# Three further matmuls of 512 columns per group in the build of a count matrix, written to a PSUM bank that nobody reads

**Trace summary.** How to read it: one execution, slowest core, us unless ns; L and a number is a source line. 1 busy time by engine, 2 the same in 40 slices (tenths; PEclk the granted TensorE clock), 3 DMA queues, 4 the chain that set the end, 5 groups by cost and what they waited for, 6 DMA issues and landing times.

```text
span 2626.9 us, 72957 instructions
## 1 busy us (share of the span) xinstructions
PE 2352.3 (90%) x30307; PEld 1820.1 (69%) x30307; DVE 1713.9 (65%) x3020; ACT 759.6 (29%) x1777; POOL 705.0 (27%) x736
## 2 busy tenths in 40 slices
PE   5499899876988888899999999879999999999997
PEld 3388544446877777444455554579999899999996
DVE  8998656888999997876000002287666677676774
ACT  2355484005777775433221111110000000000000
POOL 3100000000000000000000000077777777777775
PEclk9555699996888888899999999989999999999998
DMA  5200001572000000110000000022222222222221
GB/s 153 57 0 0 16 1 53 185 153 35 4 4 3 3 3 12 35 39 23 1 1 0 1 1 1 30 53 60 61 59 62 63 61 63 60 65 60 65 59 49
DMA packets 98609, 108.59 MB, mean 41 GB/s; under 512 B 37503, under 2 KB 71460, under 8 KB 98136
## 3 DMA queue, kind: packets, MB, share of 16 engines
q1 hardware_dynamic: 74173, 54.13, 8.2%
q0 software_dynamic: 24224, 51.30, 7.5%
HBM read 99.60 MB, written 8.14 MB: 41 GB/s over the span
## 4 chain that ended last, share of the span: by engine, by line
PE 58%; POOL 13%; DVE 12%; issue 9%; DMA 3%; SPq 1%; ACT 1%; DVEq 1%; another core or an unknown queue 1%; POOLq 0%; ACTq 0%
PE quick_ps L1618 23%; POOL quick_big L580 13%; PE quick_ps L1715 7%; PE quick_ps L1816 6%; PE quick_ps L1681 5%; PE quick_ps L1693 4%; PE quick_ps L1862 3%; PE quick_ps L1851 3%; PE quick_ps L1562 2%; PE quick_ps L1559 1%; SPq L396 1%; PE quick_ps L1596 1%; DMA quick_big<-quick_low 1%; DVE quick_hot_high L781 1%; DVE quick_hot_high L938 1%
## 5 line engine op out<-in xcount | busy, mean ns | idle before, releaser
L580 POOL DMA_INDIRECT quick_big<-quick_table,quick_idx x707 | 677.7, 959 | 1852.8 <-DMA quick_table<-quick_T 1633.4
L1618 PE MATMUL quick_ps<-quick_A,quick_T 128*128 128x512 fp8e4 (+1 forms) x2625 | 539.4, 355 | 10.5 <-DVE quick_T L809 10.5
L1816 PE MATMUL quick_ps<-quick_T,quick_A 128*128 128x128 bf16 x7575 | 475.0, 220 | 7.6 <-DVEq L1101 7.6
L1816 PEld LDWEIGHTS quick_ps<-quick_T,quick_A 128*128 128x128 bf16 x7575 | 451.9, 98 | 11.3 <-DVEq L1101 7.8
L1078 DVE TENSOR_TENSOR quick_A<-quick_ps,quick_node_id 128x640 bf16<-128x640 f32 x505 | 378.6, 817 | 30.9 <-PE quick_ps L1810 28.1
L1618 PEld LDWEIGHTS quick_ps<-quick_A,quick_T 128*128 128x128 bf16 x2625 | 217.8, 98 | 235.5 <-issue 16.8
L1851 PE MATMUL quick_ps<-quick_big 128*128 128x128 f32 x1616 | 228.6, 285 | 30.0 <-DVE quick_big L1122 29.5
L1122 DVE TENSOR_TENSOR quick_big<-quick_big,quick_ps 128x512 f32<-128x512 f32 x202 | 138.9, 687 | 165.2 <-PE quick_ps L1851 157.0
L1851 PEld LDWEIGHTS quick_ps<-quick_big 128*128 128x128 f32 x1616 | 197.1, 192 | 40.0 <-DVE quick_big L1122 38.5
L1715 PE MATMUL quick_ps<-quick_big,quick_T 128*128 128x128 f32 x1250 | 212.4, 318 | 0.4 <-issue 0.4
L1681 PE MATMUL quick_ps<-quick_hot_high,quick_hot_low 64*128 64x25 bf16 x9600 | 157.8, 173 | 59.3 <-DVE quick_hot_high L938 34.7
(11 more groups left out here) (221 smaller groups left out, 2516.3 us busy)
## 6 DMA issues: line engine op xcount, KB each, us to landing
quick_big<-quick_low SPq DMA_DIRECT2D x101, 256.0 KB, 3.9
quick_big<-quick_table,quick_idx POOLq DMA_INDIRECT x707
quick_big<-in_edge_attr_dram SPq DMA_DIRECT2D x50, 128.0 KB
quick_big<-in_edge_attr_dram SPq DMA_DIRECT2D x100, 64.0 KB
quick_wlist<-quick_big SPq DMA_DIRECT2D x1, 2080.0 KB, 7.5
quick_T<-quick_wlist SPq DMA_DIRECT2D x1, 2080.0 KB, 15.1
quick_table<-quick_T SPq DMA_DIRECT2D x6, 256.0 KB, 2.3
out_dram<-quick_X SPq DMA_DIRECT2D x6, 256.0 KB
```

Of the source, the lines that this page charges most:

```text
L580: pool.indirect_dma_start(out=out_of(r, t), out_offset=None, in_=table[:, :], in_offset=bass.IndirectOffsetOnAxis(ap=idx[:, r, t:t + 1], a ...
L1618: ins = mm(p_bank(k)[:, 0:wide_n], parts[:, j, part, :], A8[:, j, c * P:c * P + wide_n], start=(j == 0 and part == 0), stop=(j == NT - 1 a ...
L1816: ins = mm(ps[:, 6, 0:P], hot_src[:, r, j, :], T3[:, j, k, :], start=(j == 0 and k == 0), stop=(j == NT - 1 and k == 2))
```

**Old kernel.**

| | before |
|---|---|
| median of 3 runs | 2628.97 us (2627.33 to 2630.78) |
| the profiled execution, its own time | 2630.01 us |
| the profiled execution, its span | 2626.9 us |
| mean granted clock of TensorE over the span | 0.915 |
| busy share of the span, TensorE matmul (PE) | 90% |
| busy share of the span, TensorE weight load (PEld) | 69% |
| busy share of the span, VectorE (DVE) | 65% |
| busy share of the span, ScalarE (ACT) | 29% |

**Reference program.**

```python
x = _layernorm(x + _L0_gnn_ref(x, edge_index, ...))     # two GCN convolutions
x = _layernorm(x + _L1_gnn_ref(x, src, dst, edge_weight, ...))
x = _layernorm(x + _L2_gnn_ref(x, edge_index, edge_attr_16, ...))   # five layers
x = _layernorm(x + _L3_gnn_ref(x, edge_index, edge_attr_16, ...))

def _gcn_conv(h, row, col, norm, W, b, n_nodes):
    m = norm[:, None] * (h @ W)[row]
    return jax.ops.segment_sum(m, col, num_segments=n_nodes) + b
```

**Patch.** In `pair_batch`, behind each batch of eight counting matmuls, TensorE does further matmuls: one behind the first batch of a group and two behind the second, three for a group. Each has the 128 x 128 bf16 identity as weights and streams 512 bf16 columns of a constant table that lies in SBUF (the pair numbers that VectorE compares with). They all write PSUM bank 3, which nobody reads while the matrix is built. They wait for nothing, and they raise no semaphore: the batch before them has told the other engines of its end by then. The counting itself is as before.

```diff
@@ -183,6 +183,7 @@
         iota_pair16 = big[:, 8724:8724 + CG * NT].bitcast(BF16).rearrange("p (j c) -> p j c", c=CG)
+        busy_row = big[:, 8724:8724 + 256].bitcast(BF16)
         low_odd = big[:, 9200:9200 + CG * P // 2].bitcast(BF16).rearrange("p (l c) -> p l c", c=CG)
@@ -1693,6 +1694,8 @@
                         ins = mm(ps[:, 4 + 2 * r + h, c * 2 * NT:(c + 1) * 2 * NT], pair_low[r][:, :, h * CB + c],
                                  pair_high[r][:, :, h * CB + c], start=True, stop=True)
                     ins.then_inc(pair_used, 1)
+                    for _ in range(1 + h):
+                        mm(ps[:, 3, :], ident_b[:, :], busy_row, start=True, stop=True)
 
             with pe.Fori(0, NGRP // 2) as i:
```

**Outcome.** Change in run time: +3.5%.

The changed kernel takes 2719.87 us (median of 6 runs, 2718.41 to 2733.89) against 2629.75 us for the kernel before beside it (6 runs): 1.0347 times as long, with a 95% interval of 1.0331 to 1.0363. It is slower by 90 us.

The account below looks back on a forecast made before the run. It took half-clock TensorE to bound the count-matrix build; with the clock raised, VectorE would: 100 x (1.89 - 1.73) = 16 us saved, less some 3 us, so 2629 - 13 = 2616 us, range 2609 to 2752.

Parts of the forecast that it names:

- TensorE's matmuls fill most of a group, at half clock, and VectorE alone could go at 1.70 to 1.75 us: Count-matrix build: TensorE at 1.2 GHz sets the pace, its run 1.80 of a group's 1.89 us; VectorE alone would be faster.
- The denser stream is somewhat likelier than not to lift the clock: Count-matrix build: three added 512-column matmuls per group raise TensorE's clock from 0.50; chance of a faster kernel 0.55.
- If the clock rises, a counting matmul comes every 56 ns: Count-matrix build at 2.4 GHz: TensorE needs 1.55 us per group, so VectorE's 1.70 to 1.75 us sets the pace.
- the forecast gain of 13 us: Count-matrix build, clock raised: 16 us saved over 100 groups, less some 3 us for first groups at low clock.
- If it stays low, a group is 1.80 + 3 x 0.43 = 3.09 us and the kernel 2749 us: Count-matrix build, the opposing case: clock stays at 1.2 GHz, 100 groups lose 120 us; chance of slower 0.40.

**Why the prediction was wrong.**

The main cause of the 90 us: the change puts 300 matmuls of 512 columns on TensorE, which had only 0.35 us to spare in a group of 1.89 us, and TensorE's clock stayed at 1.2 GHz, where each takes 0.427 us. That is 128 us of added work. About 35 us of it filled waits that TensorE had had (a group took 1.89 us, of which the sixteen counting matmuls filled 1.54 us), and the rest, 93 us, came on top: a group went from 1.89 to 2.82 us. The first convolution behind the build starts 90.7 us later, and the span grew by 89.3 us. Nothing came back: the clock did not rise, and where it was made to, the counting that it was to speed up went no faster.

The prediction held 2616 us to be likeliest, by four steps.

- *TensorE's matmuls fill most of a group, at half clock, and VectorE alone could go at 1.70 to 1.75 us.* The figure for VectorE was right: in the kernel whose counting columns lie side by side, at the high clock, a group took 1.69 us and VectorE never waited. That TensorE alone set the pace was not: VectorE refilled each of the two buffers only behind TensorE's use of it, and use and refill together took 3.77 us for two groups, which is the 1.89 us. That the low clock was what slowed the counting was wrong, as below.
- *The denser stream is somewhat likelier than not to lift the clock.* It did not, and the bet on it turned the forecast the wrong way. The granted clock was 0.50 through the whole build, 282 us, in which TensorE had no gap. It was not the data: with dense real numbers in the added matmuls the clock was 0.50 too, and the kernel took 2724.98 us. With eight wide matmuls in a group in place of three the clock rose 8 to 10 us into the build. Three could hold it: with sixteen wide matmuls that ran straight into the build, the same three in a group kept 1.00 to its end. Where TensorE stood idle for 1.7 us between those sixteen and the build, the clock was back at 0.50 within 2 us of the first counting matmul, with none in a group and, in two kernels that read the counting operands differently, with three as well; so no run tells whether counting alone would keep it. Nor do three always fail to raise it: with the counting columns side by side the clock rose again from 0.50 after some 3 us, with the weights side by side after some 60 us. The Trainium skill (TensorE: Matmul & The Clock Gate, "What's actually happening") says that the default is the throttled state and that activity releases it. The kernel with eight wide matmuls agrees, with 0.50 up to 116 us and 1.00 from 118 us; the changed kernel was at 0.50 for all of its 282 busy us.
- *If the clock rises, a counting matmul comes every 56 ns.* This step is the deeper miss, for it was wrong whatever the clock did. With the clock lifted and held, sixteen counting matmuls still took 1.58 us, about 98 ns each, against 1.54 us at 1.2 GHz; the group took 2.22 us and the kernel 2660.67 us, 1.0141 times the kernel before (1.0101 to 1.0181). So the forecast gain of 13 us did not exist on either side of the clock. The 56 ns had been read from matmuls of the last layer, whose operands lie side by side. The counting reads its 50 columns at every sixteenth bf16 element, 32 bytes apart. With the columns read side by side a counting matmul took 59 ns at the high clock and 62 ns at the low one; with the weights alone read so, 90 and 93 ns. So it was the columns' stride and not the clock that made the 98 ns, and in none of these kernels did the clock give a counting matmul more than 3 ns. The Trainium skill (SBUF — State Buffer, "Door 1: The DMA port swizzle") says that SBUF is read in lines of 16 bytes and that each access which crosses to a new line pays. The kernel with its columns side by side agrees, 59 against 98 ns; for the weights, which had the same stride, the difference was only 8 ns.
- *If it stays low, a group is 1.80 + 3 x 0.43 = 3.09 us and the kernel 2749 us.* The mechanism was the right one and the term of the sum too large: 1.80 us is the length of a run of sixteen matmuls with the last one's way through the array (a single counting matmul lasts 0.28 us). From start to start sixteen take 1.54 to 1.56 us; with 3 x 0.427 that is the 2.82 us measured, and the kernel took 2720 us in place of 2749.

The trace of the kernel before had a warning. Its wide matmuls take 0.216 us / 512 = 0.42 ns for a column at 2.4 GHz, so about 42 ns for 50 columns at 1.2 GHz, but a counting matmul came every 98 ns or so (a run of sixteen lasts 1.76 us, the last one 0.28 us of it: 1.48 / 15). What takes more than twice its columns' need at the low clock is held by something else, and whether a higher clock moves that has to be measured. Here it did not.

What stays open: where between three and eight wide matmuls in a group the clock begins to rise was not tried, nor what holds a counting matmul at about 60 ns once its columns lie side by side, nor a kernel that counts rightly in that way, for which VectorE would have to write in another order. By the 62 ns at the low clock, sixteen would take 0.99 us and VectorE's 1.70 us would set the pace with no added work; that would save 100 x (1.89 - 1.70) = 19 us, an estimate.

**What to carry to other kernels.**

Before you pay for a higher clock, compare the pace of the matmul in question, from start to start, with its columns at the clock that it has; if it is slower than that, time the same matmul at either clock, and look at how its operands are read: here the clock gave nothing, and columns side by side took the pace from 98 to 62 ns at the low clock. Work that is added to the engine which sets the pace costs its full length less the waits that it fills, and it is worth that only if something else on the path is shown to get faster by more. For a run of pipelined matmuls take the distance between starts, not the length of the run, which holds the last one's way through the array.

**What the runs showed of the hardware that was not expected.**

- A matmul of 50 columns with operands 32 bytes apart took about 98 ns at 1.2 and at 2.4 GHz, while one of 512 columns side by side went from 0.427 to 0.216 us. With its 50 columns side by side it took 62 ns at 1.2 and 59 ns at 2.4 GHz.
- The stride of the columns cost far more than that of the weights: 98 to 59 ns without the one, 98 to 90 ns without the other, at 2.4 GHz.
- The same mix held a clock that it did not raise: three wide matmuls in a group kept 1.00 for 220 us after a lift that ran straight into the build, and stood at 0.50 for 282 us without one. With the weights side by side, where a group is a little shorter (2.73 us), the same three rose from 0.50 after some 60 us, and with the columns side by side after some 3 us.
